# Leaving out the waits that other waits of the same engine imply

### What does this kernel compute?

```python
def reference(x, ctx_1024, mask_BxS2_bf1, ...):
    x = x + _L0_xattn_ref(_layernorm(x, axis=-1), ctx_1024, ctx_1024, ...)   # a: one head of 128
    x = x + _L0_ffn_ref(_layernorm(x, axis=-1), ...)                         # b, z: 8 heads, 5 experts, the best 2
    x = x + _L1_xattn_ref(_layernorm(x, axis=-1), ctx_1024, ctx_1024, mask_BxS2_bf1, ...)  # c: 16 heads of 8
    x = x + _L1_ffn_ref(_layernorm(x, axis=-1), ...)                         # d: 3-tap conv, 512 hidden, silu
    return x
```

### What was edited?

89 calls of `need` (and of `wait_ge` on a transfer) are taken out, of some 230 in a tile: the ones whose event is certain to have happened once another wait of the same engine has been met, in the same part or an earlier one. The operations, their order in each engine's list, the buffers and the signals are as they were. In ScalarE's parts nearly every wait on the last reader of the buffer goes. The core of the diff:

```diff
             def ln_pow(t, i):
 
                 need_batch(pool, "ln_var", t - LN_FROM + 1)
-                need_each(pool, lambda s: ln_done[s], t, -1)
...
             def b_xt(t, i):
                 need(act, "b_T", t + 1)
-                need(act, "b_k", t)
-                need(act, "b_gx", t)
                 copy(b_XT[:, :], b0[:, 0:P], "b_XT")
 
             def c_xt(t, i):
                 need(act, "c_T", t + 1)
-                need(act, "c_qkv", t)
...
             def b_ks(t, i):
-                need(act, "b_S", t)
                 need(act, "b_k", t + 1)
...
             def b_exp(t, i):
                 need(act, "b_max", t + 1)
-                need(act, "b_PT", t)
...
             def b_pt(t, i):
                 need(act, "b_PT", t + 1)
-                need(act, "b_O", t)
...
             def d_gt(t, i):
 
                 need(act, "d_GT", t + 1)
-                need(act, "d_acc", t)
...
             def b_os(t, i):
                 need(act, "b_O", t + 1)
-                need(act, "z_ZP", t)
-                need(act, "b_recip", t)
...
             def d_turn(t, i):
                 need(pe, "d_q3", t + 1)
-                need(pe, "d_GTs", t)
...
             def c_proj(t, i):
                 need(pe, "c_XT", t + 1)
-                need(pe, "c_OTs", t)
...
             def b_scores(t, i):
-                for e in ("b_Q", "b_K"):
-                    need(pe, e, t + 1)
+                need(pe, "b_K", t + 1)
                 gate(pe, "pe")
...
             def c_scores(t, i):
-                for e in ("c_Q", "c_KM", "c_ng", "c_V1"):
+                for e in ("c_KM", "c_V1"):
                     need(pe, e, t + 1)
...
             def b_turnp(t, i):
                 need(pe, "b_E", t + 1)
-                need(pe, "b_K", t + 1)
...
             def b_values(t, i):
-                need(pe, "b_P", t + 1)
                 need(pe, "b_V", t + 1)
                 need(pe, "z_x2", t)
-                need(pe, "b_cmp", t + 1)
                 gate(pe, "pe")
...
             def part(t, i):    # aggr_to, three of them in a tile
                 need(dve, s + "_bn", t + 1)
-                need_batch(dve, "ln_nmr", t - off - LN_FROM)
                 gate(dve, "dve")
...
             def c_normalise(t, i):
-                need(dve, "c_OT", t)
                 need(dve, "c_r", t + 1)
...
             def d_unscale(t, i):
                 need(dve, "d_q2", t + 1)
-                need(dve, "d_rs", t + 1)
-                need(dve, "d_T", t)
```

More of the change, by code:

```diff
@@ L265, in load @@
             def load(t, i):
-                need(sp, "a_xn", t - 1)
                 need(sp, "a_xb", t - 1)
@@ L320, in a_bias @@
             def a_bias(t, i):
-                pool.wait_ge(x_in[i], tile_dmas(t, i))
                 need(pool, "a_x1", t)
@@ L328, in b_vgates @@
                 need(pool, "b_sg", t + 1)
-                need(pool, "b_VP", t)
                 sig(nc.gpsimd.tensor_tensor(b_wv[:, :], b_sg[:, :], b_mask[:, 0:NG], ALU.mult), "b_wv")
@@ L334, in b_vprod @@
                 need(pool, "b_wv", t + 1)
-                need(pool, "b_GX", t + 1)
-                need(pool, "b_V", t)
                 g = b_wv[:, :].rearrange("p (h e) -> p h e", e=E).unsqueeze(3).broadcast_to([P, H0, E, DH])
@@ L343, in b_coef @@
                 need(pool, "b_recip", t + 1)
-                need(pool, "b_mask", t + 1)
-                need(pool, "z_ZP", t)
                 sig(nc.gpsimd.tensor_tensor(b_cf[:, :].rearrange("p (h e) -> p h e", e=E),
@@ L352, in z_prod @@
                 need(pool, "b_cf", t + 1)
-                need(pool, "b_OS0", t + 1)
-                need(pool, "b_OS1", t + 1)
-                need(pool, "z_Z", t)
                 a = b_O[:, :, 0:DH].unsqueeze(1).broadcast_to([P, E, H0, DH])
@@ L360, in c_bias_add @@
             def c_bias_add(t, i):
-                need(pool, "z_x2", t + 1)
-                need(pool, "c_x3", t)
                 sig(nc.gpsimd.tensor_tensor(c_xb[:, :], x2[i][:, :], c_bias[:, :], ALU.add), "c_xb")
@@ L384, in c_masks @@
                 act.wait_ge(c_in[i], tile_dmas(t, i))
-                need(act, "c_S0", t)
-                need(act, "c_S1", t)
                 sig(nc.scalar.activation(c_ng[:, :], mrow[i][:, :], ACT.Copy, bias=-MASK_BIG, scale=MASK_BIG), "c_ng")
@@ L401, in d_xt @@
                 need(act, "d_T", t + 1)
-                need(act, "d_y", t)
                 copy(d_XP[:, 1, :], d0[:, 0:P], "d_XP")
@@ L409, in a_xt @@
                 need(act, "a_T", t + 1)
-                need(act, "a_qkv", t)
                 copy(a_XT[:, :, :].rearrange("p a b -> p (a b)"), bA[:, 0:2 * P], "a_XT")
@@ L415, in b_gxs @@
                 need(act, "b_gx", t + 1)
-                need(act, "b_VP", t)
-                need(act, "b_cmp", t)
                 copy(b_GX[:, :], b2[:, 0:2 * NG + XV], "b_GX")
@@ L421, in b_tanh @@
                 need(act, "b_GX", t + 1)
-                need(act, "b_sg", t)
                 sig(nc.scalar.activation(b_th[:, :], b_GX[:, 0:NG], ACT.Tanh, scale=0.5), "b_th")
@@ L426, in b_sigmoid @@
                 need(act, "b_th", t + 1)
-                need(act, "b_wv", t)
                 sig(nc.scalar.activation(b_sg[:, :], b_th[:, :], ACT.Copy, bias=1.0), "b_sg")
@@ L449, in c_vs @@
             def c_vs(t, i):
-                need(act, "c_qkv", t + 1)
-                need(act, "c_O", t)
                 for b in range(2):
@@ L457, in a_qkvs @@
                 need(act, "a_qkv", t + 1)
-                need(act, "a_S", t)
                 sig(nc.scalar.activation(a_Q[:, :], bA[:, 0:P], ACT.Identity, bias=a_bq[:, :]), "a_q")
                 sig(nc.scalar.activation(a_K[:, :], bA[:, P:2 * P], ACT.Identity, bias=a_bk[:, :]), "a_k")
-                need(act, "a_O", t)
                 copy(a_V[:, :], bA[:, 2 * P:3 * P], "a_v")
@@ L465, in d_tanh @@
                 need(act, "d_y", t + 1)
-                need(act, "d_g", t)
                 sig(nc.scalar.activation(d_th[:, :], d1[:, :], ACT.Tanh, scale=0.5), "d_th")
@@ L470, in a_exp @@
                 need(act, "a_max", t + 1)
-                need(act, "a_PT", t)
-                need(act, "a_recip", t)
                 sig(nc.scalar.activation(a_P[:, :], bA[:, 0:P], ACT.Exp, bias=a_small[:, 0:1],
@@ L496, in part @@
                     need(act, f"c_max{h}", t + 1)
-                    need(act, f"c_PT{h}", t)
                     for g in range(J1):
@@ L519, in z_t @@
                 need(act, "z_T", t + 1)
-                need(act, "z_out", t)
                 copy(z_ZT[:, :], b1[:, 0:ZW], "z_ZT")
@@ L531, in c_ot @@
                 need(act, "c_OT", t + 1)
-                need(act, "c_out", t)
                 copy(c_OT[:, :], c1[:, 0:P], "c_OTs")
@@ L539, in part @@
                     need_batch(act, "ln_nmr", t - off - LN_FROM + 1)
-                    need(act, free, t)
                     j = (i + off) % 2
@@ L617, in c_turn @@
                 need(pe, "c_xn", t + 1)
-                pe.wait_ge(c_in[i], tile_dmas(t, i))
                 need(pe, "c_x3", t)
@@ L636, in b_gatevals @@
                 need(pe, "b_XT", t + 1)
-                need(pe, "b_OS1", t)
-                need(pe, "z_x2", t - 1)
                 sig(mm(b2[:, 0:2 * NG + XV], b_XT[:, :], m_wg[:, :]), "b_gx")
             def b_queries(t, i):
-                need(pe, "b_XT", t + 1)
                 for j in range(J0):
@@ L647, in b_keys @@
             def b_keys(t, i):
-                need(pe, "b_XT", t + 1)
-                need(pe, "z_ZT", t - 1)
-                need(pe, "b_P", t)
                 for j in range(J0):
@@ L670, in d_hidden @@
                 need(pe, "d_XP", t + 1)
-                need(pe, "d_out", t)
                 mm(d1[:, :], onesb[0:3, :], CB[:, :], True, False)
@@ L692, in a_scores @@
             def a_scores(t, i):
-                for e in ("a_q", "a_k", "a_v"):
-                    need(pe, e, t + 1)
+                need(pe, "a_v", t + 1)
                 mm(bA[:, 0:P], a_Q[:, :], a_K[:, :], True, False)
@@ L737, in d_turng @@
                 need(pe, "d_g2", t + 1)
-                need(pe, "d_XR", t + 1)
                 for c in range(HC):
@@ L744, in d_down @@
                 need(pe, "d_GTs", t + 1)
-                need(pe, "d_g2", t + 1)
                 for c in range(HC):
@@ L758, in z_down @@
                 need(pe, "z_ZT", t + 1)
-                need(pe, "b_cmp", t + 2)
                 for c in range(3):
@@ L764, in c_values @@
             def c_values(t, i):
-                need(pe, "c_P0", t + 1)
                 need(pe, "c_P1", t + 1)
@@ L942, in a_end @@
                 need(dve, "a_O", t + 1)
-                need(dve, "a_recip", t + 1)
-                need(dve, "a_xb", t + 1)
                 need(dve, "z_x2", t - 1)
@@ L964, in b_masks @@
                 need(dve, "b_rank", t + 1)
-                need(dve, "b_wv", t)
                 need(dve, "b_cf", t)
@@ L984, in z_sum @@
                 need(dve, "z_ZP", t + 1)
```

(15 more changed lines are left out.)

### Where does the old version spend its time?

One profiled execution on the slowest core, in us unless ns is written; L12 is line 12 of the kernel. 1 busy time (PEld: TensorE's weight loads), 2 busy tenths in 40 slices (PEclk: granted clock), 3 DMA queues, 4 the chain that ended last, 5 costly groups with the idle time before them and its releaser, 6 DMA issues. The chain is left out here.

```text
span 1400.9 us, 41209 instructions
## 1 busy us (share of the span) xinstructions
PE 1213.6 (87%) x12884; PEld 877.0 (63%) x12884; DVE 1075.5 (77%) x3314; ACT 1054.6 (75%) x3778; POOL 763.0 (54%) x532
## 2 busy tenths in 40 slices
PE   1688989999899999989998999989899999989876
PEld 1566666666666666666666666666666666666642
DVE  4458778878878887887788788878878887888862
ACT  1458877887887788788778878877887887788752
POOL 1455565565556556555655665565566556556620
PEclk9879999999999999999999999999999999999986
DMA  2000000000000000000000000000000000000000
GB/s 79 8 13 9 17 11 14 15 15 7 15 15 11 11 15 15 7 15 15 13 9 15 15 7 15 15 13 9 15 15 8 15 15 15 7 15 11 10 3 6
DMA packets 42417, 19.51 MB, mean 14 GB/s; under 512 B 6853, under 2 KB 41991, under 8 KB 42378
## 3 DMA queue, kind: packets, MB, share of 16 engines
q1 hardware_dynamic: 40938, 18.20, 4.6%
q10 hardware_dynamic: 1440, 0.83, 0.2%
HBM read 14.82 MB, written 4.19 MB: 14 GB/s over the span
## 5 line engine op out<-in xcount | busy, mean ns | idle before, releaser
L358 POOL TENSOR_TENSOR z_P<-b_O,b_cf 128x2560 f32<-128x2560 f32 x64 | 290.8, 4543 | 5.3 <-POOL b_cf L346 0.4
L339 POOL TENSOR_TENSOR b_VP<-b_wv,b_GX 128x2560 f32<-128x2560 f32 x64 | 286.7, 4479 | 5.0
L324 POOL TENSOR_TENSOR a_xb<-xin,a_bv 128x128 f32<-128x128 f32 x64 | 29.1, 455 | 428.4 <-DVE x L946 428.4
L499 ACT ACTIVATE c_E<-bank,c_max 128x64 f32<-128x64 f32 x1024 | 234.0, 425 | 1.3 <-DVE c_max L978 1.3
L606 PE MATMUL bank<-W1K,d_XP 128*128 128x512 f32 x384 | 189.0, 630 | 0.0
L381 ACT ACTIVATE b_O<-bank 128x260 f32<-128x260 f32 x128 | 42.6, 384 | 127.6 <-PE bank L606 127.6
L480 ACT ACTIVATE b_E<-bank,b_max 128x64 f32<-128x64 f32 x512 | 117.1, 423 | 7.3 <-DVE b_max L973 7.3
L606 PEld LDWEIGHTS bank<-W1K,d_XP 128*128 128x128 f32 x384 | 70.0, 196 | 79.7 <-issue 79.7
L954 DVE TENSOR_TENSOR b_cmp<-bank,b_GX 128x64 f32<-128x64 f32 (+3 forms) x256 | 56.0, 223 | 58.9 <-ACT b_GX L381 58.8
L986 DVE TENSOR_TENSOR z<-z_P 128x1280 f32<-128x1280 f32 x64 | 98.2, 1535 | 0.0
L317 POOL TENSOR_TENSOR ln_r<-ln_v,halfneg 128x3 f32<-128x3 f32 x68 | 58.7, 863 | 62.1 <-DVE ln_v L925 54.9
(11 more groups left out here) (178 smaller groups left out, 3475.6 us busy)
## 6 DMA issues: line engine op xcount, KB each, us to landing
cin<-ctx_dram SPq DMA_DIRECT2D x128, 64.0 KB, 1.9
xin<-x_dram SPq DMA_DIRECT2D x64, 64.0 KB, 1.8
out_dram<-y SPq DMA_DIRECT2D x64, 64.0 KB, 1.6
mrow<-mask_dram SPq DMA_DIRECT2D x64, 0.1 KB
w1raw<-w_dram SPq DMA_DIRECT2D x1, 256.0 KB
m_wk<-m_wk_dram ACTq DMA_DIRECT2D x1, 256.0 KB, 3.8
w2raw<-w_dram SPq DMA_DIRECT2D x1, 256.0 KB
m_wq<-m_wq_dram ACTq DMA_DIRECT2D x1, 256.0 KB, 5.4
```

The lines of the kernel that those rows point to most:

```text
L339: sig(nc.gpsimd.tensor_tensor(b_VP[:, :, :, :], g, v, ALU.mult), "b_VP")
L358: sig(nc.gpsimd.tensor_tensor(z_P[:, :, :, :], a, c, ALU.mult), "z_ZP")
L499: last = nc.scalar.activation(c_E[:, h, g % J4, g // J4, :], bk[:, g * SEQ:(g + 1) * SEQ], ACT.Exp, bias=c_max[:, h, g:g + 1])
```

### What were the times without the change?

| | before |
|---|---|
| time, median of 3 runs | 1399.74 us (1398.57 to 1402.97) |
| time of the profiled execution | 1403.01 us, span 1400.9 us |
| instructions in the span | 41209 |
| PE matmul busy | 1213.6 us, 87% |
| PE weight load busy | 877.0 us, 63% |
| VectorE (DVE) busy | 1075.5 us, 77% |
| ScalarE (ACT) busy | 1054.6 us, 75% |
| GpSimd (POOL) busy | 763.0 us, 54% |
| DMA engines | 14 GB/s over the span |

### What was predicted before the run?

The prediction took a ring of dependences through TensorE to bind the kernel. 15 waits x 10 ns, 0.15 us a tile, about 10 us over 64 tiles, off 1399.7 gave 1389 us, range 1370 to 1401 us.

### Did it help?

Faster: a run takes 1.0% less time than it did.

| | before | after |
|---|---|---|
| time, median | 1399.15 us (1398.10 to 1402.97, 4 runs) | 1385.49 us (1384.82 to 1385.94, 4 runs) |
| ratio | | 0.9898, 95% interval 0.9881 to 0.9915 |
| time of the profiled execution, span | 1403.01 us, 1400.9 us | 1385.62 us, 1383.8 us |
| instructions in the span | 41209 | 36986 |

The change made the kernel 1.0% faster, by 13.7 us in the medians. The profiled execution of before lies 3.9 us above its median, so the two traces differ by more, 17.1 us.

The account below looks back on a forecast made before the run.

Parts of the forecast that it names:

- the ring of dependences: In a steady tile, dependences through TensorE bind the kernel, not any engine's work; TensorE stands idle 1.9 us of 20.4 us.
- the waits were already met: Each wait taken out is implied by another of the same engine; only its handling is saved, no operation moves.
- 15 waits on the ring at 10 ns each: Some 15 of the 89 waits stand on the ring: 0.15 us a tile, about 10 us over 64 tiles.
- two hand-overs: c_ON's end to TensorE's load, 50 ns with one wait; d_q's end to its load, 60 ns with two.
- twelve places that it named: Ring waits in b_ks, d_unscale, d_turn, b_scores, b_exp, b_turnp, b_pt, b_os, b_xt, c_xt, c_proj, d_gt.
- a busy engine hides most of VectorE's waits: Three VectorE aggregations, each behind two waits and an increment, follow 160 ns apart, so most of the wait cost is hidden.
- The strongest way to the other side: ScalarE and VectorE start other work earlier, TensorE's turns fit worse: 0.1 us a tile lost, 1406 us; slower by over 0.3%: 0.09.

### Why was the prediction right in its time and wrong in its places?

**The main cause.** The kernel became faster by 13.7 us (1399.15 to 1385.49 us, ratio 0.9898) because a few of the waits left out had put sequencer instructions between the wait that is met last and its operation, or had made the one there longer, on the ring of dependences that sets the length of a tile. With TensorE's waits alone left out the kernel took 1395.12 us for 1399.71 us of before, with VectorE's alone 1393.15 us; with ScalarE's alone, the largest share of the change, 1399.19 us, no difference clear of noise. In the traces a pair of tiles became 0.497 us shorter, and five places give that, to within 0.01 us: c_turn on TensorE 0.16 us, a_scores on TensorE 2 x 0.06, and on VectorE z_end 0.16, a_end 2 x 0.03, and the short operations from c_r to ln_v 0.10 less 0.09 us. One wait of TensorE, on the transfer c_in in c_turn, carried some 4 us: moved to a place a little earlier, with no wait left out, it brought the kernel before from 1400.59 to 1395.58 us.

**Right: the ring, not the busy time, sets a tile.** The prediction said that no engine is full and that the waits were already met, so that only their handling is saved. The operations took as long after as before, and the gain is 0.497 us in a pair of tiles, 13.4 us over the loop's 27 pairs.

**Right in direction, by another sum.** It forecast 1389 us from 15 waits on the ring at 10 ns each, spread over the engines. The measured time, 1385.49 us, lies in its range of 1370 to 1401 us. That the sum came near is luck, for its terms were others. The failing step is the one that counted and priced those 15 waits alike. About half of them were ScalarE's, and they gave nothing: with its waits out, ScalarE waited for b_O 93.2 us in 49 tiles, for 93.3 us before. The places that gave something cost far more than 10 ns each: c_turn some 155 ns in every second tile, a_scores some 60 ns in every tile (0.11 us from a_v's end to its load before, 0.05 us after). The price of 10 ns was taken from two hand-overs (50 ns with one wait, 60 ns with two) read from rows of two decimals. In the trace's nanoseconds they are 52 and 53 ns, so the 10 ns are rounding. In both the last-met wait already sat in the load itself, and the comparison could not show what a wait behind it costs. None of the twelve places that it named is among the five whose gains add up to that of a pair; the hand-overs to d_turn and c_proj kept their 53 and 51 ns.

**Wrong: that a busy engine hides most of VectorE's waits.** The prediction saw three aggregations 160 ns apart and took their waits for hidden. Those short operations lead to the layer norm that TensorE's next tile waits for. With VectorE's waits alone left out, the string from the reciprocal c_r through the three aggregations to ln_v took 0.78 us for 0.88 us in the first tile of a pair, and the kernel 6.6 us less.

**Missed: the two tiles of a pair are not alike.** The prediction read one tile. Before, the tiles of a pair took 20.25 and 20.46 us; after, 20.11 and 20.11 us. The second carried operations that work out a register for a wait's count, one of them holding the wait for c_xn, which c_turn meets last. There VectorE also began z_end, the end of stage z, 0.16 us later than in the first tile, counted from z_down's first load, and after the change it did not. That is 4.2 us over 27 pairs, and no single engine's waits brought more than 0.02 of the 0.16 us.

**The strongest way to the other side** was that engines freed a little earlier would meet the next work at a worse moment. A little of the kind shows. VectorE's string from c_r to ln_v grew in the second tile, from 0.77 to 0.86 us, where a register operation now begins some 80 ns ahead of ln_v. It stands there too with VectorE's waits alone left out, where the string took 0.74 us, so it does not explain the growth by itself. Everything else outweighed it, and every partial change had a median below that of before.

**Left open.** TensorE's waits alone should give 7.3 us by the steps in their trace and gave 4.6 us in the median, in runs that scatter over 5.5 us. VectorE's places (z_end, a_end and the aggregations) were read from the traces and not run one by one. Why z_end came 0.16 us sooner only when nearly all waits were left out is shown in part: with VectorE's alone left out, VectorE was still busy with work that had begun late, behind the input transfer.

### What carries over to other kernels?

In this kernel a wait that was already met cost nothing measurable where its instruction ran ahead of the wait that is met last. Where its instruction stood behind it, on the chain that sets the time, it cost some 30 ns (a second wait on VectorE), 60 ns (a_scores) or 155 ns (c_turn). So look for the hand-overs on the ring whose distance from producer's end to consumer's start is longer than the others' (here 0.21 and 0.11 us among 0.05 us), and look there at the sequencer's own instructions, in each tile of the unrolled body. One such lead is left: from the end of c_OT to c_down's load it is 0.11 us before and after, with an instruction that adds to a semaphore (`gate`) in between, which no run here moved. Before waits are left out wholesale, moving the one that needs a register of its own out of the way can bring a good part of the gain (here 5.0 of 13.7 us) with every wait still in place.

### What did the runs show of the hardware?

- A wait whose count comes from the loop's register may need an instruction that works out the register, and that took far more than its own 37 ns: in c_turn on TensorE the next instruction began 95 ns after its start, and the load 76 ns after the start of the EVENT_SEMAPHORE that followed. Together that is the 0.16 us by which c_turn's load came later, to within 0.02 us. The Trainium skill, "Perfetto Trace Analysis", section "Sequencer-only Instruction (DRAIN, etc)", says that for an instruction of the sequencer alone the time spent waiting and the passing on of its update lie outside the reported window. The rows here agree as far as they go: 37 ns are reported of the 95 ns to the next start, and what fills the rest stands in no row.
- An EVENT_SEMAPHORE with one wait is mostly reported as 17 ns on ScalarE, 21 ns on VectorE and 51 ns on TensorE in the trace before. With a second wait it is 38 ns on ScalarE and 50 ns on VectorE, and still 51 ns on TensorE.
- Removing 1397 of 1470 waiting instructions from ScalarE's stream in 1000 us left its four longest waits the same to 0.1 us.
